# Head and first stage on two batches at once, one per half of the partitions, woven with the second stage

## The diff under test

The input is loaded once: batch 2i on partitions 0 to 63, batch 2i+1 on 64 to 127, in four groups. The head works on 8 columns of pairs instead of 16 batches. L0 takes a pair a step, eight steps, with plain fp32 products on 64 rows each and no high and low parts; its PSUM banks for query and value hold one pair and are not doubled. The high and low parts of the later weights are made in one short piece for L1 and eight pieces in L0's steps. Constants and parameters that later stages need are loaded last. The barrier is gone, and L0's last steps are woven with L1's first. Several semaphores of later stages are merged.

```diff
+L1_COLS = SECTIONS["l1_v"][1]
+PIECE = (WCOLS - L1_COLS) // (B // 2)
...
+                z, a, k, f, b, g = (x.tensor(pe) for x in (l0, l1, l2, f2, l3, f3))
+                until(z, half)
+                pe.wait_ge(s0["kexp"], half)
+                until(a, 0)
...
+                until(a, (1, "xt"))
+                finish(z)
...
+                z, a, k, f, b, g = (x.gpsimd(pool) for x in (l0, l1, l2, f2, l3, f3))
+                until(z, half - 1)
+                pool.wait_ge(s0["c_in"], 32)
+                until(a, 0)
+                until(z, half)
+                until(a, 1)
+                finish(z)
                 finish(a)
...
+    KF, QV = [bank[6], bank[7]], [bank[0], bank[1]]
...
+    def sync(sp):
+        for i in range(GROUPS):
             for half in range(2):
-                sp.dma_start(xf[half * C:(half + 1) * C, :, :], x_feat).then_inc(x_in, 16)
-            sp.dma_start(con[:, :], consts).then_inc(w0_in, 16)
-            sp.dma_start(par[:, :], small).then_inc(w0_in, 16)
...
+                sp.dma_start(xf[rows(half), 2 * i:2 * i + 2, :],
+                             x_feat.rearrange("c (i h) n -> c i h n", h=2)[:, 2 * i:2 * i + 2, half, :]).then_inc(x_in[i], 16)
+        sp.dma_start(con[:, 0:CON_FIRST], consts[:, 0:CON_FIRST]).then_inc(w0_in, 16)
+        sp.dma_start(par[:, 0:PAR_FIRST], small[:, 0:PAR_FIRST]).then_inc(w0_in, 16)
...
+        sp.dma_start(con[:, CON_FIRST:CCOLS], consts[:, CON_FIRST:CCOLS]).then_inc(c_in, 16)
+        sp.dma_start(par[:, PAR_FIRST:SCOLS], small[:, PAR_FIRST:SCOLS]).then_inc(c_in, 16)
...
+        for s in range(GROUPS):
+            need(pe, xn_done, s - 1)
+            for u in range(2):
+                i = 2 * s + u
+                for half in range(2):
+                    row = ident[:, 2 * i + half:2 * i + half + 1].to_broadcast([P, C])
+                    last = nc.tensor.matmul(bank[4 + s % 2][rows(half), u * N:(u + 1) * N], row, nri[:, :],
+                                            start=True, stop=True)
+            last.then_inc(spread, 1)
...
+                for u in range(2):
+                    last = nc.tensor.matmul(KF[u][:, 0:N], w_raw[rows(u), slice(*SECTIONS["l0_k"])],
+                                            xf[rows(u), s, :], start=True, stop=True)
+                last.then_inc(s_["kf"], 1)
...
+            if live(s, PAIRS):
+                need(pe, s_["vc"], s)
+                need(pe, s_["qsub"], s)
+                for j in range(TB):
+                    for u in range(2):
+                        last = nc.tensor.matmul(QV[u][:, j * 2 * HID0:(j + 1) * 2 * HID0],
+                                                xf[rows(u), s, j * P:(j + 1) * P],
+                                                w_raw[rows(u), SECTIONS["l0_q"][0]:SECTIONS["l0_v"][1]],
+                                                start=True, stop=True)
+                last.then_inc(s_["qv"], 1)
-                        nc.tensor.matmul(o, xh[p][:, j * P:(j + 1) * P], wqv, start=True, stop=False)
-                        last = nc.tensor.matmul(o, xl[p][:, j * P:(j + 1) * P], wqv, start=False, stop=True)
...
+        act.wait_ge(w_in, 32)
+        nc.scalar.copy(w_hl[:, L0_COLS:L1_COLS], w_raw[:, L0_COLS:L1_COLS]).then_inc(w_hi, 1)
...
+                nc.scalar.copy(vv[p][:, :, :], QV4[:, :, HID0:2 * HID0]).then_inc(s_["vc"], 1)
+                high = ds(L1_COLS + s * PIECE, PIECE)
+                nc.scalar.copy(w_hl[:, high], w_raw[:, high]).then_inc(w_hi, 1)
...
-            def low(b, p):
-                dve.wait_ge(s_["hi"], b + 1)
-                nc.vector.tensor_tensor(xl[p][:, 0:N], xf[:, ds(b, 1), :].rearrange("p b n -> p (b n)"),
-                                        xh[p][:, 0:N].bitcast(F32), ALU.subtract).then_inc(s_["lo"], 1)
...
-            nc.gpsimd.tensor_tensor(w_hl[C:P, L0_COLS:WCOLS], w_raw[C:P, L0_COLS:WCOLS],
-                                    w_hl[C:P, L0_COLS:WCOLS].bitcast(F32), ALU.subtract).then_inc(w_hi, 1)
...
+        def low(part, k):
+            pool.wait_ge(w_hi, k)
+            nc.gpsimd.tensor_tensor(w_hl[C:P, part], w_raw[C:P, part], w_hl[C:P, part].bitcast(F32),
+                                    ALU.subtract).then_inc(w_lo, 1)
+            pool.wait_ge(w_lo, k)
+
+        low(slice(L0_COLS, L1_COLS), 1)
...
+            if live(s, PAIRS):
+                need(pool, s_["t1"], s - 1)
+                low(ds(L1_COLS + s * PIECE, PIECE), s + 2)
...
-    sb.close()
-    nc.clear_and_free_semaphores(sems)
-    nc.all_engine_barrier()
```

More of the change, by code:

```diff
@@ L59 @@
 L0_COLS = SECTIONS["l0_k"][1]
+L1_COLS = SECTIONS["l1_v"][1]
+PIECE = (WCOLS - L1_COLS) // (B // 2)
 CONSTS = {}
 _at = 0
-for _name, _n in (("ident", P), ("twice", C), ("heads", P), ("pairs", P), ("pick", 2 * B - 1),
+for _name, _n in (("ident", P), ("heads", P), ("pairs", P), ("pick", 2 * B - 1), ("twice", C),
                   ("rev", E), ("sel", EP * P)):
@@ L79 @@
 SCOLS = _at
+PAR_FIRST = SMALL["w_out"][1]
 def need(eng, sem, value):
@@ L229, in _ @@
             def _(pe):
-                a, k, f, b, g = (x.tensor(pe) for x in (l1, l2, f2, l3, f3))
+                z, a, k, f, b, g = (x.tensor(pe) for x in (l0, l1, l2, f2, l3, f3))
+                until(z, half)
+                pe.wait_ge(s0["kexp"], half)
+                until(a, 0)
+                pe.wait_ge(s0["qsub"], half)
+                pe.wait_ge(s0["vc"], half)
+                pe.wait_ge(s0["c_in"], 32)
+                pe.wait_ge(s0["w_lo"], 1)
+                until(a, (1, "xt"))
+                finish(z)
+                pe.wait_ge(s0["oadd"], half)
+                pe.wait_ge(s0["tkc"], half)
+                pe.wait_ge(s0["ctxm"], half)
+                pe.wait_ge(s0["tqc"], half)
                 until(a, half)
@@ L310, in _ @@
             def _(dve):
-                a, k, f, b, g = (x.vector(dve) for x in (l1, l2, f2, l3, f3))
+                z, a, k, f, b, g = (x.vector(dve) for x in (l0, l1, l2, f2, l3, f3))
+                until(z, half)
+                until(a, 0)
+                finish(z)
                 until(a, (half, "max"))
@@ L364, in _, with phase_first @@
             def _(sp):
+                l0.sync(sp)
                 f3.sync(sp)
-def phase_load_and_norm0(nc, sb, psum, T, w_hl, par, con, sel, vm, neg_half, euler, zero1,
-                         prm, cst, x_feat, x_tok, weights, small, consts, vmem,
-                         x_in, w0_in, w_in, t_in, ctx, W):
+def phase_first(nc, sb, sem, psum, T, w_hl, par, con, sel, vm, neg_half, euler, zero1, w_raw,
+                prm, cst, x_feat, x_tok, weights, small, consts, vmem):
     bank = [psum[:, i, :] for i in range(8)]
     ident = cst("ident")
[L374 to L394, removed]
+    PAIRS = B // 2
+    U = 2 * TB
+    GROUPS = PAIRS // 2
+    xf = sb("xf", [P, PAIRS, N])
+    gst = sb("gst", [P, PAIRS, 6])
+    gsum = sb("gsum", [P, PAIRS])
+    gmean = sb("gmean", [P, PAIRS])
+    gdev = sb("gdev", [P, PAIRS, 2])
+    gdev2 = sb("gdev2", [P, PAIRS, 2])
+    gvar2 = sb("gvar2", [P, PAIRS, 2])
+    gvar = sb("gvar", [P, PAIRS])
+    gve = sb("gve", [P, PAIRS])
+    gsd = sb("gsd", [P, PAIRS])
+    grs = sb("grs", [P, PAIRS])
+    gnd = sb("gnd", [P, PAIRS])
     g1x8 = sb("g1x8", [P, 1])
@@ L760, in phase_load_and_norm0 @@
-    sb.close()
-    nc.clear_and_free_semaphores(sems)
-    nc.all_engine_barrier()
+    pick = sb("pick", [P, 2 * B])
+    gn, gn_mm, roots = sem("gn"), sem("gn_mm"), sem("roots")
+    w0, consts_set = sem("w0"), sem("consts_set")
+    xg_done, sq_done, ss_done, xn_done = sem("xg_done"), sem("sq_done"), sem("ss_done"), sem("xn_done")
+    spread, picks = sem("spread"), sem("picks")
+    x_in = [sem(f"x_in{i}") for i in range(GROUPS)]
+    w0_in, w_in, t_in, c_in = sem("w0_in"), sem("w_in"), sem("t_in"), sem("c_in")
@@ new lines, in phase_first @@
+    w_hi, w_lo = sem("w_hi"), sem("w_lo")
+    SCALE = float(L0_D) ** -0.5
+    qm = sb("qm", [P, U * L0_HEADS])
+    qs = [sb(f"qs_{p}", [P, U, HID0]) for p in range(2)]
+    qz = sb("qz", [P, U * L0_HEADS])
+    qr = sb("qr", [P, U * L0_HEADS])
+    qn = [sb(f"qn_{p}", [P, U, HID0]) for p in range(2)]
+    qt = [sb(f"qt_{p}", [P, 2 * N]) for p in range(2)]
+    kmm = sb("kmm", [P, 1])
+    km = [sb(f"km_{p}", [P, 2, 2]) for p in range(2)]
+    ek = [sb(f"ek_{p}", [P, 2, N + MEM]) for p in range(2)]
@@ new lines, in phase_first @@
+    kz = [sb(f"kz_{p}", [P, 4, 2]) for p in range(2)]
+    ekt = [sb(f"ekt_{p}", [P, U * P]) for p in range(2)]
+    ekm = [sb(f"ekm_{p}", [MEM, 2 * P]) for p in range(2)]
+    vv = [sb(f"vv_{p}", [P, U, HID0]) for p in range(2)]
+    cx = [sb(f"cx_{p}", [P, 2, P]) for p in range(2)]
+    mm = [sb(f"mm_{p}", [P, 2, C]) for p in range(2)]
+    oo = [sb(f"oo_{p}", [P, U, C]) for p in range(2)]
+    os2 = [sb(f"os2_{p}", [P, U, C]) for p in range(2)]
+    oss = [sb(f"oss_{p}", [P, U]) for p in range(2)]
@@ new lines, in phase_first @@
+    orn = [sb(f"orn_{p}", [P, U]) for p in range(2)]
```

(186 more changed lines are left out.)

533 lines of the change are left out of this document (178 added, 355 removed).

## The computation

```python
x = x + _L0_conv_ref(_gn(x), g1, w_qkv, mem_kv, w_out, b_out, g2)
x = _L1_conv_ref(x, w_qk, w_v, gamma)
t = _to_tokens(x)
t = t + _L2_attn_ref(_ln_t(t), ...)      # then _L2_ffn_ref, _L3_attn_ref, _L3_ffn_ref
...
def _L0_conv_ref(x, g1, w_qkv, mem_kv, w_out, b_out, g2):
    xn = _rmsnorm(x, g1)                             # over the 64 channels
    q, k, v = split(einsum('oc,bchw->bohw', w_qkv, xn))   # 4 heads of 32
    k, v = concat([mem_k, k]), concat([mem_v, v])    # 4 more positions
    q = softmax(q, over the 32 of a head) * 32 ** -0.5
    k = softmax(k, over the positions)
    context = einsum('bhdn,bhen->bhde', k, v)
    out = einsum('bhde,bhdn->bhen', context, q)
    return _rmsnorm(einsum('oc,bchw->bohw', w_out, out) + b_out, g2)
```

## The kernel as it stood

| what | value |
|---|---|
| time, median of 3 runs | 837.51 us |
| profiled execution, its own time and its span | 835.46 us, 833.7 us |
| busy share PE, DVE, ACT, POOL | 88%, 62%, 61%, 26% |
| granted TensorE clock, mean | 0.923 |
| loads: input twice, constants, parameters, first weights, tokens, later weights | 2 x 1024 KB, 499.5 KB, 1312 KB, 2 x 96 KB, 1024 KB, 2 x 1508 KB |
| first TensorE product (it waits for the load of `vmem`) | 19.5 us |
| first key product of L0 | 60.7 us |
| first transpose of L1 | 145.2 us |

### Its profile

One profiled execution on the slowest core, in us unless ns is written; L12 is line 12 of the kernel. 1 busy time (PEld: TensorE's weight loads), 2 busy tenths in 40 slices (PEclk: granted clock), 3 DMA queues, 4 the chain that ended last, 5 costly groups with the idle time before them and its releaser, 6 DMA issues.

```text
span 833.7 us, 14454 instructions
## 1 busy us (share of the span) xinstructions
PE 732.6 (88%) x4116; PEld 464.4 (56%) x4116; DVE 519.7 (62%) x1672; ACT 512.6 (61%) x1328; POOL 217.7 (26%) x405
## 2 busy tenths in 40 slices
PE   0628886798899999999799999997798799999997
PEld 0327775698666666665445455443588645555543
DVE  3588995486677778778545555543689245555542
ACT  0505552575588888888466666664477366666664
POOL 0062445100244443444311111102333011111100
PEclk9967885697799999999999999999799699999999
DMA  9600000000000000000000000000000000000000
GB/s 268 130 0 1 0 0 0 1 1 1 1 1 1 0 0 0 0 0 0 2 1 1 2 1 0 0 1 1 1 2 0 1 0 8 7 7 6 7 6 13
DMA packets 2115, 9.85 MB, mean 12 GB/s; under 512 B 276, under 2 KB 1432, under 8 KB 1560
## 3 DMA queue, kind: packets, MB, share of 16 engines
q1 hardware_dynamic: 2072, 9.34, 4.4%
HBM read 8.29 MB, written 1.05 MB: 11 GB/s over the span
## 4 chain that ended last, share of the span: by engine, by line
PE 69%; DVE 7%; issue 3%; ACT 2%; POOL 1%; POOLq 0%; DVEq 0%; ACTq 0%
PE psum L1388 16%; PE psum L1377 10%; PE psum L1077 8%; PE psum L1378 7%; PE psum L1090 7%; PE psum L895 3%; PE psum L1372 2%; PE psum L1396 2%; PE psum L1064 2%; DVE sa_sm L946 2%; PE psum L847 1%; PE psum L855 1%; PE psum L1135 1%; PE psum L1349 1%; PE psum L1128 1%
## 5 line engine op out<-in xcount | busy, mean ns | idle before, releaser
L1457 ACT ACTIVATE ff_h<-psum,par 128x512 f32<-128x512 f32 x256 | 174.3, 688 | 119.6 <-PE psum L1378 117.9
L1388 PE MATMUL psum<-ff_h,par 128*64 128x512 f32 x512 | 139.8, 625 | 0.1
L1164 ACT ACTIVATE l_pr<-psum,l_nm 128x256 f32<-128x256 f32 x256 | 118.1, 480 | 15.9 <-DVE l_nm L1196 15.8
L1377 PE MATMUL psum<-ff_xh,w_hl 128*128 128x512 f32 x256 | 115.5, 451 | 1.8 <-DVE T L976 1.2
L1378 PE MATMUL psum<-ff_xl,w_hl 128*128 128x512 f32 x256 | 102.0, 399 | 0.0
L1553 DVE TENSOR_TENSOR ff_part<-psum,ff_yb 128x512 f32<-128x512 f32 x48 | 33.2, 692 | 97.7 <-ACT ff_yb L1447 97.4
L1377 PEld LDWEIGHTS psum<-ff_xh,w_hl 128*128 128x128 f32 x256 | 48.9, 191 | 75.5 <-ACT ff_h L1457 65.7
L1193 DVE TENSOR_REDUCE l_sm<-psum 128x4 f32<-128x1024 f32 x64 | 78.2, 1222 | 19.6 <-PE psum L1077 18.5
L1077 PE MATMUL psum<-l_kk,l_qq 64*128 64x256 f32 x512 | 75.3, 414 | 1.3 <-ACT l_pr L1164 1.3
L1090 PE MATMUL psum<-l_pr,l_wz 128*64 128x256 f32 x512 | 69.7, 393 | 7.4 <-POOL l_wz L1255 7.4
L1613 POOL TENSOR_TENSOR ff_ex<-euler,ff_dm 128x4 f32<-128x4 f32 x16 | 16.1, 1008 | 207.1 <-DVE ff_dm L1485 207.1
(11 more groups left out here) (224 smaller groups left out, 1501.0 us busy)
## 6 DMA issues: line engine op xcount, KB each, us to landing
w_raw<-weights SPq DMA_DIRECT2D x2, 1508.0 KB, 27.2
xf<-x_feat SPq DMA_DIRECT2D x2, 1024.0 KB, 9.9
par<-small SPq DMA_DIRECT2D x1, 1312.0 KB
T<-x_tok SPq DMA_DIRECT2D x1, 1024.0 KB, 16.8
out<-T SPq DMA_DIRECT2D x8, 128.0 KB, 1.8
con<-consts SPq DMA_DIRECT2D x1, 499.5 KB
w_raw<-weights SPq DMA_DIRECT2D x2, 96.0 KB
vm<-vmem SPq DMA_DIRECT2D x1, 2.0 KB
```

The source lines that it names most:

```text
L1164: last = nc.scalar.activation(pr[c][:, u, :], unit(c % 2, u), ACT.Exp, bias=nm[c][:, u:u + 1], scale=SCALE, accum_out=z[c][:, u:u + 1])
L1377: nc.tensor.matmul(HP[i % 2], w, xh[p][:, :], start=True, stop=False)
L1388: nc.tensor.matmul(Y[g % 2][u * C:(u + 1) * C, :], w2[:, b * C:(b + 1) * C], f["h"][(2 * m + u) % 4][:, :], start=(m % HB == 0), stop=(m % ...
L1457: nc.scalar.activation(f["h"][j % 4][:, :], HP[j % 2], ACT.Gelu, bias=b1[:, block_of(j):block_of(j) + 1]).then_inc(s_["gelu"], 1)
```

## On the chip

New time over old: 0.9352, so faster.

The kernel after the change takes 784.35 us (median of four runs, 780.06 to 785.61) against 837.74 us before. The ratio is 0.9352, 95% interval 0.9307 to 0.9397. The profiled execution took 785.61 us, its span is 783.8 us (833.7 before). The forecast was 788 us, with a range of 770 to 806 us.

A forecast was written before the change was run, and what follows sets the result against it. Up to about 160 us the kernel was taken as a serial chain, so savings there move the end: opening 34, stage 5, weaving 10, together 49 us, giving 788 us, range 770 to 806 us.

The forecast's parts named there:

- The stall of VectorE behind GpSimd's one long subtraction: Start of first stage: cutting GpSimd's 12.88 us subtraction into pieces and dropping VectorE's low parts saves about 13 us.
- The rest of the head: Opening besides the stall: wide steps halve and TensorE starts earlier; whole opening gains 34 us, first key product near 27 us.
- The first TensorE product: Head: TensorE waits for 1.5 MB of loads instead of 4 MB before its first product at 19.5 us, saving 8 to 9 us.
- the spread-and-scale loop: Head loop ahead of the first key product: four groups instead of eight, saving 4 to 5 us.
- statistics, scaling and squares give about 8 us: Head: as its wide steps halve, statistics, scaling and squares save about 8 us.
- the key product at 27 us: End of the head: the first key product, at 60.7 us before, comes near 27 us, 34 us gained.
- The stage: First stage's loop: 8.5 us a pair instead of 9.1 us, so eight pairs gain 5 us.
- The sum for VectorE: First stage: VectorE's operations of the new step, at 0.41 or 0.69 us by width, sum to about 6.3 us a pair.
- the sum for TensorE: First stage: six plain products at 0.5 us each replace twelve two-part ones at 0.4 us; about 7 us a pair.
- the 2.2 us added for GpSimd's pieces and for banks that are not doubled: First stage: allowance for GpSimd holding VectorE and undoubled query and value banks, taking VectorE's 6.3 us to 8.5 us a pair.
- The seam: First to second stage: weaving removes most of the 140 to 150 us stretch and the slow fill behind it, 10 us.
- The feared other side: First stage: serial plain products at lower clock and chained engines make a pair 15 us, total 840 us; slower given 0.03.

## Review

### Why the prediction was right, and where its steps were not

The forecast was 788 us by a gain of 49 us, and the kernel took 784.35 us against 837.74 us. The main cause of the gain is that the serial opening became shorter: the first key product comes 30.77 us earlier, with a VectorE stall of 13 us as the largest piece, and the first stage's loop is 20.92 us shorter, as a pair of batches takes 6.8 us where two batches took 9.4 us. Together these are 51.7 us; the span fell by 49.9 us. That the total came so close was luck: the stage gave 16 us more than forecast, the head, the seam and the later stages 15 us less.

- **The stall of VectorE behind GpSimd's one long subtraction: right.** Forecast 13 us; from the old kernel's 47.40 us to its first key product 13.31 us passed, and nothing like it is left. With the subtraction in one piece again, in the new kernel, one two-element VectorE operation takes 8.00 us instead of 0.23 us and ends with the subtraction, and the kernel takes 793.32 us, 9.0 us more; ScalarE's long copy ahead of the subtraction, which came back with it, has a part in these.
- **The rest of the head: right in direction, 3 us too much.** The first TensorE product came 8.98 us earlier (forecast 8 to 9), the spread-and-scale loop lost 4.22 us (forecast 4 to 5). The step that failed is "statistics, scaling and squares give about 8 us": from the first product to the first spread product it took 13.99 us after 18.25 us, 4.3 us less. Eight square-sum products, half as many, still took 6.30 us against 9.35 us, 0.79 us each instead of 0.58 us, and the short serial operations between TensorE and VectorE do not halve. TensorE's speed in the head differed between executions: with one VectorE copy added to each later step, and the head as it was, the square sums took 5.00 us, the spread loop ran at a granted clock of 1.00 instead of 0.51 for its first 3.5 us, and the first key product came at 27.03 us instead of 29.94 us, just where the forecast had it. Even there the way to the first spread product was only 5.6 us shorter than before, and the loop, 5.9 us shorter, made up for it. What decides the clock there is open.
- **What sets the start of the stage was not seen.** The forecast took the key product at 27 us as the start. The first exponentials wait for the load of the later weights, which lands at 30.85 us, and for a copy and a table load after it; in the profiled execution the head's own result came only 0.4 us before them, at 32.26 us, but in the kernel with the added copy, whose first key product came at 27.03 us and whose head was ready at 28.8 us, they still started at 32.87 us.
- **The stage: direction right, the term mis-sized by a factor of four.** Forecast 8.5 us a pair and 5 us in all; measured 6.8 us and 20.92 us. Part of the miss lies in the old step, which the forecast took as 4.55 us a batch: twelve steps average 4.70 us, 9.4 us for two. The sum for VectorE, 6.3 us, came near the 6.4 us that it was occupied, 0.7 us of them stalls behind GpSimd; the sum for TensorE, about 7 us, near the 6.43 us of its own work. What failed is the 2.2 us added for GpSimd's pieces and for banks that are not doubled: the engines' own times already hold the stalls, they overlap, and only 0.4 us a step is left over VectorE's time. One price in TensorE's sum was too high: four plain products of 256 columns take 1.06 us, 0.26 us each and not 0.5 us. The 0.5 us came from products of another form in the head, and was carried over unchecked.
- **Where those 20.9 us come from.** Two old steps took 9.4 us with VectorE occupied for 8.7 us (twice the means of twelve steps, 4.70 and 4.35 us); a pair takes 6.8 us with 6.4 us. So the step fell by 2.6 us, VectorE's time by 2.3 us. An operation on twice the width costs 0.67 us against two of 0.41 us, and two low parts of 0.50 us are gone. The old kernel with VectorE's low parts shortened took 833.6 us, a ratio of 0.997, and its stage was only 2.1 us shorter, as TensorE at its lower clock then kept a step at 5.12 us; so the missing low parts alone do not explain the gain. How it divides between the wider operations, the fewer products and the clock that stays at 1.00 was not separated.
- **What sets the new step: TensorE and VectorE, almost level.** With the weight pieces taken out of the steps, four steps in a row took 6.43 us each, TensorE was busy for all of it and VectorE for 6.0 to 6.1 us. With the pieces, the kernel after the change has steps of 6.37 to 6.62 us between groups of key transposes, and in its chain of waits TensorE leads from 44.28 to 60.79 us, VectorE from there to 82.47 us. A VectorE copy of 0.66 us more in each step made these steps 6.86 to 6.93 us, with TensorE waiting. The forecast had no sum in which the longer of the two engines simply sets the step.
- **The seam: wrong.** The forecast gave weaving 10 us. From the last key transposes to the second stage's third query-key product, 29.33 us became 28.76 us. Without the weave this seam takes 32.45 us, and the kernel 790.19 us. Weaving gives 3.7 us, but the seam without it is 3.1 us longer than the old one: the first stage's drain, now of pairs, takes 14.98 us instead of 10.76 us. The trace shows GpSimd copying the second stage's first tokens only at 87.92 us, after a weight piece that ends at 87.85 us, and its third at 102.74 us, after the first stage's last addition; that this order costs the seam was not tried by itself.
- **The later stages** lost 2.36 us between the two profiles. Four runs of the new kernel span 5.6 us, so no cause is claimed.

The feared other side, 15 us a pair with plain products at the lower clock, did not come: the granted clock stayed at 1.00 in the steady steps, where it had swung between 0.50 and 1.00 before.

### What to carry to other kernels

Look in the timeline for a tiny VectorE operation that lasts as long as a GpSimd one and ends with it; cutting the long operation and spreading its pieces takes the stall out of the serial opening. When batches are joined into wider operations, sum the new operations of each engine, take the longest sum, and do not add a reserve for waits which that engine's own durations already hold (here 6.43 us of TensorE and 6.4 us of VectorE made steps of about 6.5 us once the loop ran); and price the fill and drain again, since a step with twice the work also drains for longer. After a head is shortened, look for the load that it meets next.

### What was not expected of the hardware

- A two-element scalar operation of VectorE that stays in SBUF stood for 8.00 us behind GpSimd's subtraction, and a reduction from PSUM just before it did not (0.69 us).
- The loop on pairs kept the granted TensorE clock at 1.00 from 42 to 76 us. Before, single steps had means from 0.50 to 1.00: three steps at 0.50 lasted 4.55 to 5.07 us, two at 1.00 4.66 and 4.52 us.
- The same head ran at different TensorE speeds in two executions: its spread loop began at a granted clock of 0.51 in one and ran at 1.00 in the other, after 2.55 us of idle time in both, and took 5.43 us and 3.75 us.
- Running four plain products on alternating row halves, or two on one half and then two on the other, makes no difference: 1.06 and 1.07 us. The Trainium skill, "TensorEngine Tiling (Array Packing)", section "Key Properties", says that different tiles can work in parallel; no gain from alternating them shows in these records.
- The load of 3 MB of later weights landed anywhere from 29.0 to 33.0 us with the same order of loads, and the start of the first stage went with it.
